# Combine weights of every second expert unit spread over the partitions by broadcast transfers from memory instead of by TensorE

**Profiler page.** How to read it: one execution, slowest core, us unless ns; L and a number is a source line. 1 busy time by engine, 2 the same in 40 slices (tenths; PEclk the granted TensorE clock), 3 DMA queues, 4 the chain that set the end, 5 groups by cost and what they waited for, 6 DMA issues and landing times. The chain is left out here.

```text
span 1134.9 us, 21687 instructions
## 1 busy us (share of the span) xinstructions
PE 1092.2 (96%) x7867; PEld 321.3 (28%) x7868; DVE 620.2 (55%) x1733; ACT 1026.1 (90%) x1127; POOL 130.1 (11%) x137
## 2 busy tenths in 40 slices
PE   3499999999999999999999999999999999999998
PEld 3122222222222222222222222222222222233333
DVE  8433455646464646363736464646555442386766
ACT  1299999999999999999999999999999999956554
POOL 3305011111111111101010101010101000000000
PEclk9899999999999999999999999999999999999999
DMA  2623131323141414141324132322322231024333
GB/s 55 128 60 67 57 85 37 97 46 95 34 114 30 116 32 105 43 105 44 104 44 104 44 97 52 94 54 79 69 78 60 58 81 58 15 59 134 105 99 102
DMA packets 59457, 83.47 MB, mean 74 GB/s; under 512 B 11132, under 2 KB 23932, under 8 KB 59324
## 3 DMA queue, kind: packets, MB, share of 16 engines
q1 hardware_dynamic: 57068, 81.42, 27.8%
q10 hardware_dynamic: 1776, 0.24, 0.1%
q0 software_dynamic: 480, 0.06, 0.1%
HBM read 40.90 MB, written 39.85 MB: 71 GB/s over the span
## 5 line engine op out<-in xcount | busy, mean ns | idle before, releaser
L1325 ACT ACTIVATE probs<-psum 128x1024 f32<-128x1024 f32 x1024 | 941.0, 1244 | 26.2 <-PE psum L1587 26.2
L1603 PE MATMUL psum<-probs,VA 128*32 128x512 f32 x4096 | 546.8, 606 | 1.5 <-issue 0.4
L1587 PE MATMUL psum<-QA,KA 54*128 54x512 bf16 x2048 | 331.8, 385 | 8.8 <-issue 4.0
L1587 PEld LDWEIGHTS psum<-QA,KA 54*128 54x128 bf16 x2048 | 82.1, 93 | 484.9 <-ACT probs L1325 446.9
L1397 DVE STREAM_TRANSPOSE oT<-psum 128x512 f32<-128x512 f32 x64 | 45.9, 717 | 206.7 <-PE psum L1603 206.6
L1603 PEld LDWEIGHTS psum<-probs,VA 128*32 128x32 f32 x4096 | 81.7, 108 | 151.3 <-issue 131.5
L1360 ACT ACTIVATE probs<-psum,b 128x1024 f32<-128x1024 f32 x64 | 68.0, 1111 | 41.7 <-PE psum L1656 41.7
L1500 DVE TENSOR_TENSOR probs<-probs,psum 128x1024 f32<-128x1024 f32 x64 | 78.1, 1221 | 37.4 <-PE psum L1666 21.8
L1656 PE MATMUL psum<-m_x,w 64*128 64x512 f32 x256 | 60.7, 591 | 0.0
L1680 PE MATMUL psum<-probs,w 128*64 128x512 f32 x240 | 57.3, 598 | 0.0
L1264 POOL TENSOR_TENSOR p_rstd<-p_ve,neg_half 128x8 f32<-128x8 f32 x16 | 32.0, 1998 | 209.0 <-DVE p_ve L453 209.0
(11 more groups left out here) (177 smaller groups left out, 796.8 us busy)
## 6 DMA issues: line engine op xcount, KB each, us to landing
QA<-q_parts_d SPq DMA_DIRECT2D x64, 192.0 KB
KA<-k_parts_d SPq DMA_DIRECT2D x64, 192.0 KB
q_parts_d<-qk_parts SPq DMA_DIRECT2D x32, 192.0 KB, 2.5
k_parts_d<-qk_parts SPq DMA_DIRECT2D x32, 192.0 KB, 2.7
xT<-in_xT SPq DMA_DIRECT2D x16, 256.0 KB, 2.7
q_parts_d<-qk_parts SPq DMA_DIRECT2D x32, 128.0 KB, 2.6
k_parts_d<-qk_parts SPq DMA_DIRECT2D x32, 128.0 KB, 2.5
x_d<-x2T SPq DMA_DIRECT2D x16, 256.0 KB, 2.1
```

The source lines that it names most:

```text
L1325: nc.scalar.activation(probs[:, k % PROB_BUFS, :], score_buf(buf_of(k)), ACT.Exp).then_inc(exped, 1)
L1587: last = pe.matmul(score_buf(buf_of(k))[:, (g % 2) * BANK:(g % 2 + 1) * BANK], KA[rows_of(h, SCORE_ROWS), h // 2, jt * P:(jt + 1) * P], QA ...
L1603: last = pe.matmul(o_acc[32 * g:32 * g + 32, :], VA[:, jt, h, :], probs[:, k % PROB_BUFS, (g % 2) * BANK:(g % 2 + 1) * BANK], start=(jt == ...
```

**Starting point.**

| what | us |
|---|---|
| median of 3 runs (lowest to highest) | 1136.37 (1136.01 to 1136.89) |
| the profiled execution | 1136.74 |
| its span in the profile | 1134.9 |
| TensorE matmul busy | 1092.2 (96%) |
| ScalarE busy | 1026.1 (90%) |
| VectorE busy | 620.2 (55%) |
| L1666 `weight_rows`, 128 matmuls, busy and mean of one | 24.7, 382 ns |
| L1656 `hidden_rows`, 256 matmuls, busy and mean of one | 60.7, 591 ns |
| L1680 `sum_experts`, 240 matmuls, busy and mean of one | 57.3, 598 ns |
| L1500 `gate`, 64 instructions, busy and mean of one | 78.1, 1221 ns |

**Computes.**

```python
logits = tokens @ router_w.T
probs = softmax(logits)
rw, re = top_k(probs, 2)
rw = rw / maximum(rw.sum(-1, keepdims=True), 1e-12)
combine = zeros((N, 8)).at[arange(N)[:, None], re].set(rw)
out = tokens
for e in range(8):
    h = gelu(tokens @ w1[e] + b1[e])
    out = out + combine[:, e:e+1] * (h @ w2[e] + b2[e])
```

**Patch.** The even units are as before. For the odd units TensorE no longer spreads the weights. VectorE lays out the 128 x 64 weights of each image by a copy and a transpose of 32 x 32 blocks, four small transfers store them to memory, one row of 1024 weights for each expert, and for each odd unit two transfers load the rows of its two experts, each to 64 partitions (256 KB each, in pieces of 2 KB). They land in the room of `H_all`, which the attention has left by then, in four buffers. The gate of an odd unit reads its weights there instead of in PSUM.

```diff
--- before.py
+++ after.py
@@ -63,6 +63,7 @@
 PAIRS = NX // 2
 UNITS = PAIRS * NB
 COMB_SLOTS = 8
+WEIGHT_BUFS = 4
 COMB_COPIES = ((0, 24), (24, 48), (48, 64))
 
 POST_UNITS = {2: "out_proj", 12: "post_t", 16: "router", 32: "combine_t"}
...
@@ -137,6 +138,7 @@
     H_all, ident, ident_bf = (pool[k] for k in ("H_all", "ident", "ident_bf"))
     q_parts_d, k_parts_d, fb_d = (scratch[k] for k in ("q_parts", "k_parts", "fb"))
     x2_d, cT_d, h2_d = scratch["x2"], scratch["cT"], scratch["h2"]
+    comb_d = scratch["comb"]
     ctx = ExitStack()
     with ctx:
         def sb(name, shape, dt):
...
@@ -179,6 +181,8 @@
         comb_rest = sb("comb_rest", [P, NCH, NX], F32)
         comb_parts = sb("comb_parts", [P, NCH, COMB_SLOTS, NX], BF16)
         cT = sb("cT", [P, BANK], BF16)
+        comb_by = sb("comb_by", [P, 2, NX * (NCH // 2)], F32)
+        combB = sb("combB", [P, 2, 32], F32)
 
         w1 = sb("w1", [P, PAIRS, P], F32)
         w2 = sb("w2", [P, PAIRS, D], F32)
...
@@ -299,6 +303,9 @@
         router_exped = sem("router_exped")
         comb_ready = sem("comb_ready")
         cT_stored = sem("cT_stored")
+        comb_laid = sem("comb_laid")
+        comb_turned = sem("comb_turned")
+        comb_stored = sem("comb_stored")
         lead_chain = sem("lead_chain")
         prep_chain = sem("prep_chain")
         post_chain = sem("post_chain")
...
@@ -313,6 +320,7 @@
         EDGE_CHAIN = 28
         AUG_DMAS = 2 * 2 + 2 + 2
         PARTS_STORES = 16 * 12
+        COMB_STORES = QUARTERS
         FB_SCORED, FB_MAXED, FB_MOVED, FB_CHAIN = FB_UNITS + 1, FB_UNITS + 1, 48, 4
         LEAD_CHAIN, PREP_CHAIN, POST_CHAIN, EVAC_CHAIN = 3, 7, 20, 5
         EVAC_BASE = (0, 1, 2, 3, EVAC_CHAIN)
...
@@ -377,6 +385,12 @@
             def store_combine(bq):
                 sp.dma_start(cT_d[bq, :, :], cT[:, :]).then_inc(cT_stored, 16)
 
+            def store_weights(bq):
+                sp.wait_ge(comb_turned, bq + 1)
+                for c in range(NCH // 2):
+                    sp.dma_start(comb_d[bq].rearrange("t (r c i) -> c r t i", c=NCH // 2, i=32)[c],
+                                 combB[32 * c:32 * c + 32, :, :]).then_inc(comb_stored, 16)
+
             def load_rows(hg):
                 pairs = slice(2 * hg, 2 * hg + 2)
                 for par in range(2):
...
@@ -400,7 +414,8 @@
                     sp.dma_start(QA[r:r + 1, 2 * hg:2 * hg + 2, :].rearrange("o h i -> o (h i)"),
                                  shift_row[heads, :]).then_inc(aug_loaded[hg], 16)
 
-            return load_x, all_parts, first_parts, store_x2, store_tokens, store_combine, load_rows, load_zeros, load_shift
+            return (load_x, all_parts, first_parts, store_x2, store_tokens, store_combine, store_weights, load_rows, load_zeros,
+                    load_shift)
 
         def pool_steps(g):
 
...
@@ -688,9 +703,18 @@
                 close()
                 v.tensor_copy(comb_parts[:, :, 3:6, :], comb_parts[:, :, 0:3, :]).then_inc(comb_ready, 1)
 
+            def turn_weights(bq):
+                v.tensor_copy(comb_by[:, :, :].rearrange("p t (e c) -> p c t e", e=NX),
+                              comb[:, :, :].rearrange("p (c t) e -> p c t e", t=2)).then_inc(comb_laid, 1)
+                v.wait_ge(comb_laid, bq + 1)
+                if later(bq):
+                    v.wait_ge(comb_stored, 16 * COMB_STORES * bq)
+                v.transpose(combB[:, :, :].rearrange("p t i -> p (t i)"),
+                            comb_by[:, :, :].rearrange("p t r -> p (t r)")).then_inc(comb_turned, 1)
+
             tokens_steps = (measure_tokens, spread_tokens, centre_tokens, scale_tokens, add_tokens, turn_tokens)
             rank_steps = (share_experts, compare_above, compare_equal, break_ties, add_ties, rank_experts)
-            weigh_steps = (choose_experts, weigh_experts, part_weights)
+            weigh_steps = (choose_experts, weigh_experts, part_weights, turn_weights)
             return post_step, tokens_steps, rank_steps, weigh_steps
 
         def tensor_steps(pe):
...
@@ -1140,10 +1164,12 @@
         gated = probs[:, H_BUFS:2 * H_BUFS, :]
         hid = [psum[:, 2 * BANK * i:2 * BANK * (i + 1)] for i in range(2)]
         wgt = psum[:, 4 * BANK:6 * BANK]
+        wgt_rows = [H_all[:, 2 * NCH * i:2 * NCH * (i + 1), :].rearrange("p c d -> p (c d)") for i in range(WEIGHT_BUFS)]
         ysum = o_acc
         last_ysum = [ysum, psum[:, 0:BANK]]
 
         tokens = [sem(f"m_tokens_{i}") for i in range(2)]
+        rows_spread = [sem(f"m_rows_spread_{i}") for i in range(WEIGHT_BUFS)]
         hidden = sem("m_hidden")
         weights = sem("m_weights")
         gelued = sem("m_gelued")
...
@@ -1162,7 +1188,9 @@
         with nc.Block() as block:
             @block.sync
             def _(sp):
-                load_x, all_parts, first_parts, store_x2, store_tokens, store_combine, load_rows, load_zeros, load_shift = sync_steps(sp)
+                steps = sync_steps(sp)
+                load_x, all_parts, first_parts, store_x2, store_tokens, store_combine, store_weights = steps[:7]
+                load_rows, load_zeros, load_shift = steps[7:]
 
                 def body(b):
                     order = aux_order(b)
...
@@ -1187,6 +1215,7 @@
                         store_tokens(b - 1)
                         sp.wait_ge(aux_drained, aux_count(b, "combine_t"))
                         store_combine(b - 1)
+                        store_weights(b - 1)
                     if b + 1 < NB:
                         sp.wait_ge(scored, BLOCKS * (b + 1))
                         load_rows(1)
...
@@ -1198,10 +1227,20 @@
                     sp.wait_ge(cT_stored, 16 * (b + 1))
                     if b >= 2:
                         sp.wait_ge(hidden, PAIRS * (b - 1))
-                        sp.wait_ge(weights, PAIRS * (b - 1))
+                        sp.wait_ge(weights, PAIRS // 2 * (b - 1))
                         sp.wait_ge(summed, PAIRS * (b - 2) + 1)
                     sp.dma_start(m_x2[:, b % 2, :], x2_d[b, :, :]).then_inc(tokens[b % 2], 16)
                     sp.dma_start(m_cT[:, b % 2, :], cT_d[b, :, :]).then_inc(tokens[b % 2], 16)
+
+                def load_weights(u):
+                    b, m, i = u // PAIRS, u % PAIRS, u // 2 % WEIGHT_BUFS
+                    if m == 1:
+                        sp.wait_ge(comb_stored, 16 * COMB_STORES * (b + 1))
+                    if u >= 2 * WEIGHT_BUFS:
+                        sp.wait_ge(gated_ready, u - 2 * WEIGHT_BUFS + 1)
+                    for e in range(2):
+                        sp.dma_start(wgt_rows[i][D * e:D * e + D, :].rearrange("p (t n) -> p t n", t=2),
+                                     comb_d[b].rearrange("t (e n) -> e t n", e=NX)[2 * m + e].partition_broadcast(D)).then_inc(rows_spread[i], 16)
 
                 def load_residual(b):
                     sp.wait_ge(h2_stored, 16 * QUARTERS * (b + 1))
...
@@ -1230,14 +1269,19 @@
                         load_tokens(1)
                         load_residual(0)
                         load_residual(1)
+                        for i in range(WEIGHT_BUFS):
+                            load_weights(2 * i + 1)
                     body(b)
                 for u in range(UNITS):
+                    if u % 2 and u > 1 and u + 2 * WEIGHT_BUFS - 2 < UNITS:
+                        load_weights(u + 2 * WEIGHT_BUFS - 2)
                     if POST_UNITS.get(u - 1) == "post_t":
                         sp.wait_ge(aux_drained, END + POST.index("post_t") + 1)
                         store_x2(NB - 1)
                     if POST_UNITS.get(u - 1) == "combine_t":
                         sp.wait_ge(aux_drained, END + POST.index("combine_t") + 1)
                         store_combine(NB - 1)
+                        store_weights(NB - 1)
                     if u == G_UNIT + 1:
                         store_tokens(NB - 1)
                     if u % PAIRS == 3 and u // PAIRS + 2 < NB:
...
@@ -1384,7 +1428,7 @@
                 post_step, tokens_steps, rank_steps, weigh_steps = vector_post(v)
                 measure_tokens, spread_tokens, centre_tokens, scale_tokens, add_tokens, turn_tokens = tokens_steps
                 share_experts, compare_above, compare_equal, break_ties, add_ties, rank_experts = rank_steps
-                choose_experts, weigh_experts, part_weights = weigh_steps
+                choose_experts, weigh_experts, part_weights, turn_weights = weigh_steps
 
                 def evacuate(b, g, turn=True):
 
...
@@ -1491,13 +1535,18 @@
                             choose_experts(st)
                             weigh_experts(st)
                             part_weights(st)
+                            turn_weights(b - 1)
 
                 def gate(u):
                     v.wait_ge(gelued, u + 1)
-                    v.wait_ge(weights, u + 1)
+                    if u % 2:
+                        v.wait_ge(rows_spread[u // 2 % WEIGHT_BUFS], 32 * (u // (2 * WEIGHT_BUFS) + 1))
+                    else:
```

(16 more changed lines are left out.)

**Outcome.** Change in run time: -0.39%.

The kernel after takes 1132.51 us (median of 5 runs, 1129.93 to 1133.68) against 1136.88 us of the kernel before (5 runs, 1136.01 to 1137.25). The ratio is 0.9961, with a 95% interval of 0.9950 to 0.9972: 4.4 us faster, where 7.1 us had been forecast. The runs of the kernel after also lie further apart, 3.75 us against 1.24 us.

What follows compares the result with a forecast made beforehand. TensorE was taken to set the expert stage's pace, busy 39.90 of 40 us. Removing 0.22 us from each of 32 turns takes 7.0 us off the path, with additions beside it: 1129.3 us, range 1126.5 to 1134.0.

Steps and rivals of the forecast that it cites:

- What the removed work is worth: Expert stage, TensorE: each two-unit turn of 4.13 us loses its second weight step, 0.22 us; 32 turns give 7.0 us.
- Broadcast transfers come in time for their gates: Expert stage, odd gates: loads land in 2.6 us, issued some 12 us ahead, so queueing of several us would be absorbed.
- A load of this size lands in 2.6 us: Expert stage, added 256 KB loads: 2.6 us to land, issued about six units ahead of their gate.
- The DMA near 0.8 busy: Expert stage transfers: 134 GB/s added to 106 makes 240 to 247 GB/s, against bursts of 288 to 292 GB/s.
- The rival: Expert stage: one-row reads at half burst rate, 5.0 us of transfers per turn, ending near 1163 us; slower by over 0.2%: 0.11.
- The preparation falls into idle time: Attention stage: a 128 x 64 copy and transpose on VectorE and four small stores fall into idle time.

**Why the prediction was right or wrong.**

The forecast was 1129.3 us with a range of 1126.5 to 1134.0, and 1132.51 us was measured. The direction and the range held; the reasoning missed a cost of 3.65 us that took almost half of the gain. It also missed savings of some 1.4 us beyond the removed steps, and without these the time would have come out at 1133.9 us, at the upper end of the range. So it is in part luck that the range held.

- **What the removed work is worth: right.** The forecast was that each turn of two units loses the second weight step, 0.22 us, so that 32 turns give 7.0 us. In the traces two turns, one of them with the product of `b2`, took 8.43 us before and 8.00 us after where nothing disturbed them, which is 0.22 us for each turn. The expert stage (from the first hidden step to the last product of VectorE) took 142.25 us before, and 133.92 us when the waits described below were gone: 8.33 us less.
- **Terms that were left out of the sum: some 1.4 us.** Up to the first product of `b2` the stage took 10.14 us before and 8.89 us with the third token buffer. Two removed weight steps are 0.43 us of these 1.25 us. The other 0.8 us come from two waits of the kernel before for a gate, 0.76 and 0.53 us, since the single weight buffer in PSUM had to be read first; they are gone, but TensorE now waits there for the gelu in part. The last weight step gave 0.52 us in place of 0.22 us, and a hold of 0.26 us, where a gate was late while VectorE was busy with the last image's combine weights, is gone.
- **Broadcast transfers come in time for their gates: right.** They were forecast to land in 2.6 us, issued some 12 us ahead. They took a median of 5.5 us, and VectorE was idle for 0.1 us in all before the 32 odd gates.
- **The step that failed: "A load of this size lands in 2.6 us and is issued about six units, some 12 us, ahead of its gate, so queueing of several us would be absorbed."** For the gates this held. What failed is that it looked at the added loads alone and put their cost for the old ones at nothing. The loads of the tokens and combine weights of the image after next go over the same DMA, and they can't be issued before the sums have released their buffers, some 4.4 us ahead of the first hidden step that needs them. Before, they landed in 2.6 us, with some 2 us to spare. With the broadcasts beside them, three of the 14 loads of combine weights in the stage landed only after 5.17, 5.45 and 6.35 us, with 4.0, 4.4 and 5.4 us to their use, and TensorE stood still: 2.7 us idle in three places. Each place costs more than its idle time. The matmuls of the hidden step could not overlap the end of the weight step, some 0.16 us, and the eight of them took 1.99 us from start to end instead of 1.88 us. From the start of the weight step to the end of the hidden steps the three places are 1.05, 1.29 and 1.15 us longer than an undisturbed one, 3.5 us together; a fourth load, which landed after 4.4 us, cost 0.14 us. The whole stage was 137.57 us with them and 133.92 us without, 3.65 us.
- **The DMA near 0.8 busy: a little too low.** Its share was 0.82 to 0.94 at 229 to 245 GB/s. The gigabytes per second that a share of 1 would give fell from 106 / 0.34 = 312 to 238 / 0.89 = 267. The rival, that these transfers run at half the burst rate and the gates wait for them, did not come about.
- **The preparation falls into idle time: not quite.** With the copy, the transpose and the stores alone, and all the weight steps still on TensorE, the kernel took 1137.51 us against 1136.49 us. The 95% interval of that 1.0 us is 0.1 to 2.2 us. In its trace 0.57 us lie in the expert stage, most of it where the copy and the transpose made a gate late. Its attention stage was not longer in the trace. Yet all five kernels with the preparation have 0.45 to 1.3 us more outside the expert stage than the kernel before, as the median time less the length of the stage. That is about what lies between the 4.7 us that the stage gained (8.33 less 3.65) and the 4.0 us between the medians, 1136.49 us of the kernel before in 15 runs and 1132.51 us. Where it arises stays open.

The main cause of the measured outcome: the change takes 8.3 us of work and waits from TensorE, which sets the pace of the expert stage, and gives 3.65 us back because the traffic of the broadcasts makes some of the token loads, whose time from issue to use is only some 4.4 us, land late. Three kernels show it. With only the first four pairs of broadcasts the kernel took 1129.43 us. With all of them issued but an eighth of the bytes it took 1128.87 us, so that it isn't the issuing (which made one of the three late pairs only 0.3 us later). With the whole change and a third buffer for the tokens, so that their loads start one image earlier, it took 1128.81 us, though the token loads then landed in a median of 6.6 us. All three have an expert stage of 133.9 us. The five runs of the kernel after lie 3.75 us apart, against 0.74 us with the third buffer. Late landings that vary from run to run would fit that, but only one of the five was traced, and the five runs of the kernel with an eighth of the bytes, which waits for no load in its trace, lie 1.8 us apart.

The page "DMA: Bandwidth & Descriptors" of the Trainium skill, in "Anatomy of one DMA", puts a transfer at about 2.0 us and its bytes over 436 GB/s, which is an estimate of 2.6 us for 256 KB; its fit is for transfers of GpSimd, and the trace before, with those of SyncE, agrees with 2.6 us. For 128 KB the same fit gives an estimate of 2.3 us, where the trace before has 2.6 us. Both are landings on a DMA that is 0.34 busy: at 0.89 the same 256 KB took a median of 5.5 us as a broadcast and 2.9 us as a load of tokens. The same page of the Trainium skill, in "Latency and other measured facts", has the latency of memory rise from 0.2 us on average to 2 us at high load. The longer landings point the same way, but no run here separates latency from waiting behind other transfers.

What stays open: whether the tokens wait for the broadcasts issued before them or share the engines with those issued behind them, since their order on the queue was not changed in any run (two of the three late loads come soon after stores of the last image, which come only once, and the third after ordinary broadcasts alone); and whether the 64 reads of one row cost more than 64 reads of different rows.

**What to carry to other kernels.**

When a change puts traffic on an idle DMA, don't ask only whether the new transfers come in time. List the old ones with the time from their issue to their first use, and ask which has the least to spare: here it was 4.4 us against a landing of 2.6 us, and no share of busy time showed it. A buffer more for just those loads is cheap (3 KB of each partition here) and gave back all that the traffic had cost on TensorE.

**What was not expected of the hardware.**

- In the expert stage the landing of the 14 equal loads of 128 KB spread from 2.5 to 3.1 us at a DMA share of 0.34 to 0.41, and from 2.6 to 6.4 us at 0.82 to 0.94. The median moved only from 2.6 to 3.1 us; the tail made the loss.
- A VectorE product of 128 x 1024 with one operand in PSUM took 1220 ns, and with all of them in SBUF 1217 ns, while the broadcasts added some 130 GB/s of traffic (238 less 106).
- After a wait of 0.8 to 1.0 us TensorE's next eight matmuls took 1.99 us from start to end instead of 1.88 us, at a granted clock of 1.00, and their start no longer overlapped the step before, 0.16 us. So a wait cost some 0.3 us beyond its idle time. In these places the first weight load of the hidden step began together with its first matmul (both at 1107.44 us), and in an undisturbed turn 0.23 us before it (1098.17 and 1098.40 us). (The ends of matmuls are modelled; the lengths of the whole stage, 137.57 and 133.92 us, bear the sum out.)
